# Summing and rooting the norms of the first six items on chip instead of by way of DRAM

**Profiler page.** The page is one execution under the profiler, slowest core; times in us unless marked ns, Lnnn a source line. Parts: engine busy times, 40 slices in busy tenths (PEclk is TensorE's granted clock), DMA queues, the critical chain, the costliest instruction groups (busy, mean ns, idle before and its releaser), DMA issues.

```text
span 894.1 us, 46474 instructions
## 1 busy us (share of the span) xinstructions
PE 812.4 (91%) x21034; PEld 567.4 (63%) x21034; DVE 727.2 (81%) x1489; ACT 697.2 (78%) x1844; POOL 158.8 (18%) x272
## 2 busy tenths in 40 slices
PE   3889468999999999999999889999999999898886
PEld 3634135676676666677666656667666667777765
DVE  6646488999898899999889788999899899768544
ACT  3355367999899889999889768899899898667751
POOL 8000011111111122111111121111111212111010
PEclk9999779999999999999999989999999999999998
DMA  6210212121111111111211221212111110000002
GB/s 159 82 48 25 72 60 60 60 60 40 38 40 39 48 54 58 56 51 29 62 40 39 59 59 59 60 39 74 40 39 37 35 32 30 16 16 5 4 1 47
DMA packets 33943, 41.80 MB, mean 47 GB/s; under 512 B 5266, under 2 KB 25044, under 8 KB 33748
## 3 DMA queue, kind: packets, MB, share of 16 engines
q1 hardware_dynamic: 33748, 38.85, 15.1%
HBM read 37.60 MB, written 1.25 MB: 43 GB/s over the span
## 4 chain that ended last, share of the span: by engine, by line
PE 83%; ACT 7%; DVE 3%; issue 3%; DMA 3%; SPq 0%; ACTq 0%; DVEq 0%
PE psum L943 19%; PE psum L1093 7%; PE psum L978 6%; PE psum L1025 5%; PE psum L1013 5%; PE psum L1071 4%; PE psum L1058 4%; PE psum L953 4%; PE psum L1065 4%; PE psum L1044 3%; PE psum L949 3%; PE psum L1051 3%; PE psum L1077 2%; PE psum L1082 2%; PE psum L969 2%
## 5 line engine op out<-in xcount | busy, mean ns | idle before, releaser
L1411 DVE SCALAR_TENSOR_TENSOR qkv<-pad,chan,qkv 128x512 f32<-128x512 f32 x288 | 208.0, 750 | 13.6 <-ACT qkv L655 13.4
L943 PE MATMUL psum<-hT,gw 128*128 128x512 f32 x384 | 192.1, 626 | 12.3 <-DVE pad L1408 11.5
L943 PEld LDWEIGHTS psum<-hT,gw 128*128 128x128 f32 x384 | 67.9, 196 | 75.0 <-issue 72.7
L1452 DVE TENSOR_TENSOR kq<-kq,tot 128x512 f32<-128x512 f32 x160 | 109.9, 687 | 0.0
L1467 DVE COPY_PREDICATED pairs<-masks,psum 128x256 f32<-128x256 uint8 x160 | 87.7, 548 | 25.0 <-PE psum L978 22.6
L501 POOL TENSOR_TENSOR inverse<-turned,corner 128x256 f32<-128x256 f32 x32 | 24.3, 759 | 342.7 <-DVE turned L1419 342.7
L1025 PEld LDWEIGHTS psum<-ysum,turned 32*32 32x32 f32 x3072 | 34.4, 109 | 74.1 <-issue 73.9
L633 ACT ACT_TABLE_LOAD x58 | 74.4, 1283 | 8.6 <-PE psum L1082 6.3
L1419 DVE STREAM_TRANSPOSE turned<-psum 128x128 f32<-128x128 f32 x128 | 39.9, 312 | 47.3 <-ACT natural L637 47.3
L1013 PEld LDWEIGHTS psum<-natural,pairs 32*32 32x32 f32 x4096 | 48.0, 107 | 42.3 <-issue 34.6
L660 ACT ACTIVATE sdec<-state,gamma 128x128 f32<-128x128 f32 x232 | 71.7, 422 | 0.0
(11 more groups left out here) (175 smaller groups left out, 1785.9 us busy)
## 6 DMA issues: line engine op xcount, KB each, us to landing
rr<-norm_rows SPq DMA_DIRECT2D x32, 512.0 KB, 4.3
bb<-beta_rows SPq DMA_DIRECT2D x32, 256.0 KB, 3.4
gw<-in_L_attn_Wq SPq DMA_DIRECT2D x16, 128.0 KB, 3.8
gw<-in_L_attn_Wk SPq DMA_DIRECT2D x16, 128.0 KB, 3.7
gw<-in_L_attn_Wv SPq DMA_DIRECT2D x16, 128.0 KB, 3.6
gwo<-in_L_attn_Wo SPq DMA_DIRECT2D x4, 512.0 KB, 5.9
x<-in_L_attn_hidden_states SPq DMA_DIRECT2D x4, 256.0 KB, 4.4
gfb<-in_L_attn_Wfb SPq DMA_DIRECT2D x16, 64.0 KB, 4.0
```

What stands on the lines that cost most here:

```text
L943: last = eng.matmul(two(bank[to]), gw[:, t, kt, hh * D:(hh + 1) * D], two(hT[:, kt])[:, :, h * PW:(h + 1) * PW], start=(kt == 0), stop=(kt ...
L1411: return eng.scalar_tensor_tensor(out=piece(t, i), in0=pad[:, t, :, tap:tap + PW], scalar=tap_weight(t, tap, i), in1=piece(t, i), op0=ALU. ...
L1452: return eng.tensor_tensor(right, right, lower.rearrange("p (a n o) -> p a n o", a=1, o=1).broadcast_to((P, 2, HU // h, h)), ALU.mult)
```

**Timings so far.**

| what | value |
| --- | --- |
| time, median of 2 | 892.43 us (887.83 to 897.03) |
| the profiled execution | 896.19 us, span 894.1 us |
| busy share of the span: TensorE, VectorE, ScalarE | 91%, 81%, 78% |
| GpSimd | 18% |
| granted clock, 45 to 75 us | 1.00 |
| granted clock, 90 to 105, 105 to 120, 120 to 135 us | 0.66, 0.77, 0.84 |
| TensorE busy in 90 to 105 us | 4.99 of 15 us |
| TensorE busy in 300 to 500 us | 196.53 of 200 us |
| sums of the six first items start at | 46.92, 59.13, 70.91, 85.69, 105.75, 122.68 us |
| load of `rr`, issue to landing | 3.3 / 4.3 / 5.3 us (min / median / max of 32) |

**Computes.**

```python
def _l2norm(x, eps=EPS_L2):
    return x * jax.lax.rsqrt(jnp.sum(x * x, axis=-1, keepdims=True) + eps)
...
q = _l2norm(jnp.einsum('bsd,de->bse', hidden_states, Wq).reshape(b, s, H, D))
k = _l2norm(jnp.einsum('bsd,de->bse', hidden_states, Wk).reshape(b, s, H, D))
v = jnp.einsum('bsd,de->bse', hidden_states, Wv).reshape(b, s, H, D)
q = _causal_dwconv_silu(q.reshape(b, s, -1), conv_q).reshape(b, s, H, D)
k = _causal_dwconv_silu(k.reshape(b, s, -1), conv_k).reshape(b, s, H, D)
v = _causal_dwconv_silu(v.reshape(b, s, -1), conv_v).reshape(b, s, H, D)
...
attn = _delta_rule(q, k, v, g_forget, beta, scale=D ** (-0.5))
```

**Modification.** For items 0 to 5 TensorE multiplies the squares with the full 128x128 matrix of ones, so that all partitions hold the sum; first for the queries, and, once ScalarE has taken the Ln out of the bank, for the keys in the same bank. ScalarE writes both Ln and both Exp at 128x512 straight into `rr`, and VectorE waits for each half. The store and the load of these items are gone; from item 6 on all is as before.

```diff
+EARLY = 6
...
                 if 0 <= im2 < NCK:
                     after(root_ready, im2 + 1)
-                    eng.dma_start(norm_rows.rearrange("a (q n) -> (a q) n", q=2 * B), root[0:P:QUARTER, :]).then_inc(norm_stored, 16)
+                    if im2 >= EARLY:
+                        eng.dma_start(norm_rows.rearrange("a (q n) -> (a q) n", q=2 * B), root[0:P:QUARTER, :]).then_inc(norm_stored, 16)
...
                 if 0 <= im2 < NCK:
-                    landed(norm_stored, im2 + 1)
-                    eng.dma_start(rr[:, :, :].rearrange("p t n -> p (t n)"), norm_rows.broadcast_to((P, 2 * UN))).then_inc(in_norm, 16)
+                    landed(norm_stored, im2 + 1 - EARLY)
+                    if im2 >= EARLY:
+                        eng.dma_start(rr[:, :, :].rearrange("p t n -> p (t n)"), norm_rows.broadcast_to((P, 2 * UN))).then_inc(in_norm, 16)
...
+            def early_logarithm(i):
+                eng.wait_ge(early_sum, i + 1)
+                if i > 0:
+                    eng.wait_ge(q_normed, i)
+                    eng.wait_ge(k_normed, i)
+                eng.activation(rr[:, 0], bank[NN_BANK][:, :], ACT.Ln, bias=eps[:, 0:1]).then_inc(early_log, 1)
+
+            def norm_logarithm(i):
+                if i < EARLY:
+                    return eng.activation(rr[:, 1], bank[NN_BANK][:, :], ACT.Ln, bias=eps[:, 0:1])
+                return eng.activation(root, bank[NN_BANK][:, 0:PW], ACT.Ln, bias=eps[:, 0:1])
+
+            def norm_exponent(i):
+                if i < EARLY:
+                    eng.activation(rr[:, 0], rr[:, 0], ACT.Exp, scale=-0.5).then_inc(early_root, 1)
+                    return eng.activation(rr[:, 1], rr[:, 1], ACT.Exp, scale=-0.5)
+                return eng.activation(root, root, ACT.Exp, scale=-0.5)
...
                 if 0 <= im5 < NCK:
+                    if im5 < EARLY:
+                        table(LN_EXP)
+                        early_logarithm(im5)
                     after(norm_done, im5 + 1)
                     table(LN_EXP)
-                    eng.activation(root, bank[NN_BANK][:, 0:PW], ACT.Ln, bias=eps[:, 0:1]).then_inc(norm_ln, 1)
+                    norm_logarithm(im5).then_inc(norm_ln, 1)
...
                     after(norm_ln, im5 + 1)
                     table(LN_EXP)
-                    eng.activation(root, root, ACT.Exp, scale=-0.5).then_inc(root_ready, 1)
+                    norm_exponent(im5).then_inc(root_ready, 1)
...
-            def channel_sums():
+            def channel_sums(i):
+                if i < EARLY:
+                    eng.matmul(bank[NN_BANK][:, :], ones[:, :], sq[:, 0, :], start=True, stop=True).then_inc(early_sum, 1)
+                    eng.wait_ge(early_log, i + 1)
+                    return eng.matmul(bank[NN_BANK][:, :], ones[:, :], sq[:, 1, :], start=True, stop=True)
                 for t in range(2):
                     for b in range(B):
...
-                    landed(in_norm, im5 + 1)
+                    if im5 < EARLY:
+                        eng.wait_ge(early_root, im5 + 1)
+                    landed(in_norm, im5 + 1 - EARLY)
...
                 if 0 <= im5 < NCK:
+                    if im5 < EARLY:
+                        eng.wait_ge(root_ready, im5 + 1)
                     normalize(1, im5).then_inc(k_normed, 1)
```

More of the change, by code:

```diff
@@ L176, in build @@
         pool_free, early_squared = sems("pool_free early_squared")
-        wos_ready, = sems("wos_ready")
+        wos_ready, early_sum, early_log, early_root = sems("wos_ready early_sum early_log early_root")
         in_beta = sems("in_beta_even in_beta_odd")
@@ L1139, in slot @@
                     after(og_ready, im5 - 6)
-                    channel_sums().then_inc(norm_done, 1)
+                    channel_sums(im5).then_inc(norm_done, 1)
                 if 0 <= n0 < NCK:
```

**Estimate beforehand.** The prediction took TensorE and the filter taps to limit the filling. Items 0 to 5 summed to +6.8 us, less 2 to 3 us from the clock, so about +4 us: 896.5 us, range 886 to 906.

**Effect.** Change in run time: +1.7%.

| what | value |
| --- | --- |
| time, median of 11 | 911.53 us (904.93 to 917.51) |
| time before, median of 10 on the same chip | 897.11 us (887.83 to 902.23) |
| ratio | 1.0167, 95% interval 1.0125 to 1.0209: slower, by 1.2 to 2.1% |
| the profiled execution | 904.2 us, span 902.1 us (before 896.19 and 894.1) |
| busy share: TensorE, VectorE, ScalarE | 91%, 81%, 78% |

The whole page hardly moved, so the filling has to be read alone. The timeline of the changed kernel around item 1 answers to the earlier trace rows: sum, Ln, sum, Ln, Exp, Exp, first taps, taps, normalization, next query product.

A forecast was written before the change was run, and what follows sets the result against it.

The forecast's parts named there:

- the DRAM way was already covered: In the first items, TensorE and filter taps limit the same stretch; waits only 0.89 us (item 0), 0.25 us (item 1).
- The sum by items: Filling, items 0 to 5: later taps and TensorE products cost time, item 3's shorter wait gains 4.3 us; together +6.8 us.
- The delay of the taps: On ScalarE, product, Ln, product, Ln, Exp, Exp run serially before the first taps, which come 2.8 us later per item.
- TensorE's own delay: In the filling, TensorE's later products come about 1.9 us later; item 2, bound by TensorE, loses that much.
- The 2 to 3 us given back by the clock: Less idle TensorE around item 3, whose eight records took 5.05 us against 3.67 at the high clock, gives back 2 to 3 us.
- The level of the kernel before: The starting time of the whole kernel before the change, taken from two times with median 892.43 us.

**Why the prediction was wrong.**

The kernel was forecast at 896.5 us, 886 to 906, and measured 911.53 against 897.11 us before, ratio 1.0167 (1.0125 to 1.0209). The direction was right. Whether the loss stays within 2%, which was given a chance of 0.95, the interval leaves open, though 1.67% lies inside. The size was wrong: 14.4 us were lost where 4 were forecast. Between the forecast time and the measured one lie 15.0 us: 4.7 by a level of the kernel before that was set too low, 1.3 by delays sized too small, 2.8 by a clock gain that was subtracted and did not come on top, and about 6 that no trace locates.

**The main cause is an order on ScalarE.** In this kernel ScalarE gives the two first filter taps of an item only behind the roots of the next item's norms, VectorE does six taps (4.06 us) behind these, and only then normalizes. The change put two products, two Ln and two Exp in series in front of the taps. They now start 4.85 us after the sum of squares instead of 1.53. Two runs show that this costs. With nothing changed but the first taps moved ahead of the roots, the changed kernel fell from 1.0167 to 1.0060 times the kernel before, 9.5 us of the 14.9 that 1.0167 makes on that chip. With norms through DRAM as ever, and only 3.1 us of idle work put on ScalarE ahead of the first taps of these six items, the old kernel took 1.0168 times its time, as much as the change. Item by item the two agree where taps stand in the way (14.7, 20.4 and 24.4 us for items 1, 4 and 5, against 15.0, 20.3 and 23.8 in the change). That their totals agree is in part luck: item 3 became 3.2 us longer with the taps held back and 3.7 us shorter in the change. The order is not the whole account of the items either. With the first taps ahead about half of what the six items won came at item 3, and item 5 stayed at 24.7 us where the kernel before has 20.3.

**That the DRAM way was already covered: right.** It was said that for item 1 VectorE waited only 0.25 us for the rows, and for item 0 TensorE only 0.89 us for the normalization; item 0 became 1.2 us longer and item 1 3.1 us. The waits for DMA stood on the page with 19.4 us in three places, and looked like a gain of that size; 12.0 us of that, at item 0, was VectorE idle with nothing else to do while TensorE had its own products, and 7.1 us at item 3 was the one wait on the path.

**The sum by items: right in every sign, 1.3 us too low together.** An item's time is that from its sum of squares to the next item's; the change in it, by the mean of two traces of each kernel, in us:

| item | forecast | measured |
| --- | --- | --- |
| 0 | +1.0 | +1.2 |
| 1 | +2.6 | +3.1 |
| 2 | +1.9 | +0.7 |
| 3 | -4.3 | -3.7 |
| 4 | +2.8 | +3.3 |
| 5 | +2.8 | +3.4 |
| together | +6.8 | +8.1 |

The delay of the taps was mis-sized: 3.3 us and not 2.8. TensorE's own delay, put at 1.9 us, was 2.3: after the first sum of item 0 it went on with the next product 48.32 - 45.45 = 2.87 us later, before 47.49 - 46.92 = 0.57 us. A product that stands alone took 1.12 us and not 0.92, which was a quarter of four products in a row; and the Ln out of PSUM took 0.69 us, not the 0.63 of the row that it was priced by. The row was one with an immediate bias, and this Ln has its bias from a tile. The Trainium skill's page "ScalarE: Activation LUTs" (section "What ACT_TABLE_LOAD costs") gives a function with a pointer operand as 280 ns + 0.833 ns for each element, 706 ns at 512, and one with immediates as 186 ns + 0.833 ns, 612 ns; the trace agrees with 0.69 us for this Ln and 0.61 us for the last Exp.

**The 2 to 3 us given back by the clock: wrong.** Less idle time at item 3 was to let TensorE run the following product at the high clock. TensorE waited 4.14 us there instead of 10.04, as the timeline of the changed kernel shows:

```profile
99.13 1.29 DVE L1436 TENSOR_TENSOR pad<-psum,rr 128x512 f32<-128x512 f32 x2
...
99.96 5.24 PE L967 MATMUL psum<-hT,gw 128*128 128x512 f32 x8 [4.14 <-DVE pad L1436]
```

The eight records took 5.24 us here and 5.33 in the second trace of the change, against 5.05 and 5.60 in the two of the kernel before: nothing was given back there. A smaller gain came at item 2, which lost 0.7 us where 1.9 were forecast, at a granted clock of 1.00 and 0.90 against 0.88 and 0.79. Over the six items the granted clock was in fact higher after the change, 0.92 and 0.90 against 0.86 and 0.84, but that was nothing to subtract: the measured times by item already hold it, and they add up to +8.1 us. With the change at item 3 alone those records took 6.68 us in the one traced execution, and the kernel 0.9978 (0.9930 to 1.0027) of its time: in that execution the shorter wait was partly paid back. With the first taps ahead TensorE did not wait there, the records took 3.60 us, and the item fell to 10.6 us.

Next comes the stretch from 41 to 165 us as a whole. The columns are its length, the busy us and instructions of TensorE's matmul and weight load, VectorE, ScalarE and GpSimd, then the granted clock, the DMA share and GB/s. The kernel before:

```profile
41.00:165.00 124.00, 95.44 (x1441) 48.56 (x1443) 82.62 (x147) 74.49 (x148) 11.25 (x21) 0.88 0.15 48
```

The change:

```profile
41.00:165.00 124.00, 95.06 (x1138) 46.46 (x1138) 74.46 (x130) 75.83 (x135) 11.16 (x20) 0.90 0.08 22
```

The change with the first taps ahead of the roots:

```profile
41.00:165.00 124.00, 104.60 (x1544) 53.90 (x1545) 86.53 (x153) 86.74 (x168) 11.34 (x21) 0.93 0.08 23
```

The change halves the DMA share, and TensorE gets 303 records fewer done in the same time at a slightly higher clock; with the taps ahead it gets 103 more done than before.

**The level of the kernel before: too low.** It was taken from two times, median 892.43 us; ten gave 897.11. That alone is 4.7 us of the distance between forecast and result.

**What stays open: about 6 of the 15 us.** From the sum of item 0 to the end, two traces of the kernel before take 847.2 and 849.5 us, two of the change 856.7 and 857.5: 8.7 us more, while the timed runs say 1.0167 twice, 14.4 us by the medians of the first comparison and 14.9 us by the ratio of the second (1.0118 to 1.0217, so 10.5 at least). Some of this distance lies in which executions were traced. The two of the change took 7.3 us less and 5.1 us more than the medians of their series, those of the kernel before 0.9 us less and 2.6 us more. The second trace of the change is also from a chip on which the kernel before has a median of 890.56 us, the second of the kernel before from one on which it has 895.18. And the time ahead of item 0's sum, which the change does not touch, was 46.9 and 45.8 us before and 45.5 and 49.0 us in the change. A distance of this size is left in the other runs in which items 0 to 2 go the new way, both from that faster chip. With the first taps ahead the six items take 2.6 to 4.8 us less than before, but the kernel 5.3 us more (2.5 to 8.2); with only items 0 to 3 changed, the items take 1.1 to 3.3 us more, but the kernel 13.5 us more (9.4 to 17.5). In the two runs in which those items go through DRAM, items and time agree: 13.7 to 15.9 us beside 15.0 with the taps held back in the old kernel, and -3.7 to -1.5 beside -2.0 with the change at item 3 alone. Where the rest lies was not found. From the sum of item 8 to the end the two traces of the change take 706.0 and 705.3 us, those of the kernel before 706.3 and 704.9, so they do not hold it there; with items 0 to 3 changed that part took 709.2 us and with the first taps ahead 715.2. All traces have there slots of 23.0 us and irregular longer ones, and one profiled execution of each kernel cannot tell a habit from chance there. The mean granted clock does not explain it: on a straight line through the times of each kernel over their mean clock, at 0.970, the kernel before takes 891.9 us and the change 904.9 on the same chip (four executions of the change).

**What to carry to other kernels.**

A wait that ends on a DMA is worth only what is left of it when the next thing is already due: look at what else the waiting engine, and the engines behind it, would have had to finish by then (here six taps of 4.06 us, which left 0.25 us). When work is moved onto an engine that issues in a fixed order, price not only its busy time but how much later everything behind it in that order starts, and which engine waits for the first of these; here the first taps came 3.3 us later, items 1, 4 and 5 paid 3.1 to 3.4 us of that each, and moving two instructions ahead of the new work brought back 9.5 of 14.9 us. The Trainium skill's page "TensorE: Matmul & The Clock Gate" (section "Architectural detail: the array is 16× 32×32, not 1× 128×128") calls ScalarE's and VectorE's queues strictly first in, first out; the traces agree: in each of them the first taps stand where the program has them, at 63.57 us behind the Exp of 63.05 in the change.

**What the runs showed of the hardware.**

A shorter stop of TensorE was not always a cheaper restart. At item 3, after 12.81, 10.04 and 9.91 us of waiting the next eight records took 5.68, 5.05 and 5.60 us, and after 4.14 us they took 5.24, 5.33, 5.37 (items 0 to 3 changed) and, with item 3 alone changed, 6.68 us; without a wait 3.60 us. The length of the wait alone does not set it: at item 1, with the taps held back, they took 3.67 us after a wait of 3.53 us. Also, the same kernel can have an item at 14.8 or 16.4 us (item 2 before) or 15.6 or 17.0 us (item 2 of the change), with a granted clock in it of 0.88 against 0.79 and of 1.00 against 0.90; so single items are compared over more than one trace.
